# Mixture of experts by token: gate products on two pairs of sequences, and a new order of the first projections

## The edit

The mixture is now computed with tokens on the partitions: the f16 parts of the normalised x are the stationary operand, four experts' weights (128x512) the moving one, and a bank holds the products of one sequence with four experts. All 20 experts are split. VectorE multiplies two of the four sequences with their gates and adds them straight into x or, for odd experts, into a second sum (`half`); ScalarE multiplies those of the other two sequences and GpSimd adds them. The bias is one fp32 matmul with the transposed gates. `mixed` counts the steps of VectorE, `behind(k)` waits until all but the last k are done. The loops over the groups are unrolled. At the start the keys of group 0 are projected and stacked before the queries, x is loaded in two parts, and ScalarE scales the query weights.

```diff
+EQ = 4
+EQUADS = E // EQ
+    def behind(self, k):
+        self.eng.wait_ge(self.sem, self.n - k)
...
+        WH = [Qst[2][:, k, :] for k in range(4)] + [Kst[2][:, 0, :]]
+        SB = [EF[0:2], EF[2:4], EF[4:6], EF[0:2], [Oraw[:, k, :] for k in range(2)]]
+        VBANKS, SBANKS = [(PA0, PA1), (PB0, PB1)], [PO1, PO0]
...
# ScalarE
+            def scaled_products(g, k):
+                for i in range(2):
+                    act.wait_ge(S["act_ps"], 10 * g + 2 * k + i + 1)
+                    if k == 3:
+                        act.wait_ge(S["mix_add"], 8 * g + i + 1)
+                    elif g > 0 and k == 4:
+                        act.wait_ge(S["x2_ready"], g)
+                    elif g > 0:
+                        act.wait_ge(S["mix_add"], 8 * (g - 1) + (6, 2, 4)[k] + i + 1)
+                    for j in range(EQ):
+                        last = nc.scalar.activation(SB[k][i][:, j * D:(j + 1) * D], SBANKS[i][:, j * D:(j + 1) * D], ACT.Identity,
+                                                    scale=G4[g % 2][:, 2 + i, EQ * k + j:EQ * k + j + 1])
+                    last.then_inc(S["act_mixed"], 1)
+            def mix_group(g):
+                gates, inputs = g + 1 < GROUPS, g + 2 < GROUPS
+                act.wait_ge(S["gates_done"], g + 1)
+                scaled_products(g, 0)
+                if gates:
+                    inputs_high(g + 1)
+                    gate_exp(g + 1)
+                scaled_products(g, 1)
+                if inputs:
+                    ln_norm(g + 2, g + (LN2 + 2), "t2_ps", g + 2)
+                if not gates:
+                    ln_norm(0, LN3, "t2_ps", GROUPS)
+                scaled_products(g, 2)
+                if inputs:
+                    gate_input(g + 2)
+                scaled_products(g, 3)
+                scaled_products(g, 4)
+                if inputs:
+                    gate_gelu(g + 2)
+                if gates:
+                    gates_by_expert(g + 1)
+                else:
+                    linear_t(0, 1)
...
# GpSimd, in mix_group(g)
+                for k in range(1, EQUADS):
+                    for i in range(2):
+                        pool.wait_ge(S["act_mixed"], 10 * g + 2 * k + i + 1)
+                        if k > 1:
+                            pool.wait_ge(S["mix_add"], 8 * g + 2 * (k - 2) + i + 1)
+                        g_.tensor_tensor(SB[k][i], SB[k][i], SB[k - 1][i], ALU.add).then_inc(S["mix_add"], 1)
+                pool.wait_ge(S["mix_add"], 8 * g + 8)
+                step(g_.tensor_tensor(Oraw[:, :, 0:2 * D], Oraw[:, :, 0:2 * D], Oraw[:, :, 2 * D:4 * D], ALU.add))
+                step(g_.tensor_tensor(Oraw[:, :, 0:D], Oraw[:, :, 0:D], Oraw[:, :, D:2 * D], ALU.add))
+                pool.wait_ge(S["y_mixed"], mixed(g, 1) + 1)
+                late = X[:, g * GB + 2:g * GB + GB, :]
+                g_.tensor_tensor(late, late, Oraw[:, :, 0:D], ALU.add).then_inc(S["x2_ready"], 1)
...
# VectorE
+            def mix_pair(g, k):
+                dve.wait_ge(S["vec_ps"], EQUADS * g + k + 1)
+                for j in range(EQ):
+                    for b, ps in enumerate(VBANKS[(EQUADS * g + k) % 2]):
+                        if k == 2 and j == 0:
+                            mix.settle()
+                        elif mix.n > 3:
+                            mix.behind(3)
+                        to = half[g % 2][:, b, :] if j % 2 else X[:, g * GB + b, :]
+                        product, gate = ps[:, j * D:(j + 1) * D], G4[g % 2][:, b, EQ * k + j:EQ * k + j + 1]
+                        if k == 0 and j == 1:
+                            mix.later(v.tensor_scalar_mul(to, product, gate))
+                        else:
+                            mix.later(v.scalar_tensor_tensor(to, product, gate, to, ALU.mult, ALU.add))
+            STAGES = {0: (5, 6), 1: (7, 8, 9), 2: (10, 11), 3: (12, 13, 14, 15)}
+            def mix_group(g):
+                dve.wait_ge(S["gates_done"], g + 1)
+                for k in range(EQUADS):
+                    mix_pair(g, k)
+                    if k == 0 and g > 0:
+                        add_half(g - 1, 8)
+                    if k == 1:
+                        add_bias(g)
...
+                    if g + 1 < GROUPS:
+                        for stage in STAGES.get(k, ()):
+                            gate_stage(g + 1, stage)
+                    if k == 0:
+                        if g + 2 < GROUPS:
+                            ln_stats(g + 2, g + (LN2 + 2))
...
# TensorE
+            def products(g, k, b, ps):
+                own = XH[g % 2][:, cols_of(b)]
+                mm(ps[:, :], own, WH[k], start=True, stop=False)
+                mm(ps[:, :], own, WL[k], start=False, stop=False)
+                return mm(ps[:, :], XL[g % 2][:, cols_of(b)], WH[k], start=False, stop=True)
+            def for_vector(g, k):
...
+                d = EQUADS * g + k
+                if d >= 2:
+                    pe.wait_ge(S["y_mixed"], mixed(*divmod(d - 2, EQUADS)))
+                for b, ps in enumerate(VBANKS[d % 2]):
+                    last = products(g, k, b, ps)
+                last.then_inc(S["vec_ps"], 1)
+            def for_scalar(g, k):
+                for i in range(2):
+                    if g or k:
+                        pe.wait_ge(S["act_mixed"], 10 * g + 2 * k + i - 1)
+                    products(g, k, 2 + i, SBANKS[i]).then_inc(S["act_ps"], 1)
+            def mix_group(g):
...
+                for_vector(g, 0)
...
+                for_scalar(g, 0)
+                if g > 0:
+                    transpose_gates(g)
+                for_vector(g, 1)
+                if gates:
+                    gate_logits(g + 1)
+                for_scalar(g, 1)
+                weighted_bias(g)
+                for_vector(g, 2)
+                for_scalar(g, 2)
+                for_vector(g, 3)
+                if inputs:
+                    gate_transposes(g + 2)
...
+                for_scalar(g, 3)
+                if inputs:
+                    gate_hidden(g + 2)
+                for_vector(g, 4)
+                for_scalar(g, 4)
...
# TensorE, start
+            pe.wait_ge(S["w_keys"], W_OWN)
+            keys(0)
             pe.wait_ge(S["normed"], 1)
             transposes(M0, xn, "xnT_ps")
-            pe.wait_ge(S["w_attn"], W_ATTN)
             queries(0)
-            keys(0)
```

More of the change, by code:

```diff
@@ L128, in build @@
         red = sb("red", [T, GB])
[L129 to L136, removed]
+        G4 = [sb(f"G4{u}", [T, GB, EPAD]) for u in range(2)]
+        half = [sb(f"half{u}", [T, 2, D]) for u in range(2)]
+        GTr = sb("GTr", [128, T])
+        WH = [Qst[2][:, k, :] for k in range(4)] + [Kst[2][:, 0, :]]
+        WL = [Kst[2][:, k, :] for k in range(1, 4)] + [Qst[0][:, k, :] for k in range(2)]
+        XH = [Qst[0][:, 2, :], Kst[0][:, 0, :]]
+        XL = [Qst[0][:, 3, :], Kst[0][:, 1, :]]
+        EF = [Eq[k][:, :, :].rearrange("d i t -> d (i t)") for k in range(6)]
+        SB = [EF[0:2], EF[2:4], EF[4:6], EF[0:2], [Oraw[:, k, :] for k in range(2)]]
         scratch = [XN2T[:, k * W:(k + 1) * W] for k in range(6)]
@@ L253, in stack, with stack_keys @@
                 sp.dma_start(dst[u][:, q, :], src[32 * q:32 * q + 32, :, :]).then_inc(STACKED[u][q], 16)
+            def stack_keys(n):
+                sp.wait_ge(S["k_hi"], n + 1)
+                sp.wait_ge(S["k_lo"], n + 1)
+                for q in range(QUADS):
+                    stack(Kst, KS[0], n % BUFS, q)
             for n in range(-1, GROUPS + 1):
@@ L269, in _ @@
                         stack(Qst, QS[0], (n + 1) % BUFS, q)
[L270 to L273, removed]
+                    if n >= 0:
+                        stack_keys(n + 1)
                 if n >= 0 and n + 2 < GROUPS:
@@ L315, in _ @@
         def _(act):
[L316 to L319, removed]
+            for j, dst, src, bias, done in ((1, Wk0, "WkT0", "bk0", "w_keys"), (0, Wq0, "WqT0", "bq0", "w_queries"),
+                                            (2, Wv0, "WvT0", "bv0", "w_values")):
+                act.dma_start(dst[:, :], a[src]).then_inc(S[done], 16)
+                act.dma_start(cols[:, j:j + 1], column(bias)).then_inc(S[done], 16)
+            scale_q = float(1.0 / np.sqrt(np.float32(HD)))
             def parts_read(u, count):
@@ L346, in gate_input @@
                 act.wait_ge(S["t2_ps"], n + 1)
-                nc.scalar.copy(group(XN2T, n, W), M0[:, :]).then_inc(S["t2_ready"], 1)
+                nc.scalar.activation(group(XN2T, n, W), M0[:, :], ACT.Copy, scale=SCALE1).then_inc(S["t2_ready"], 1)
             def gate_gelu(n):
@@ L354, in gate_gelu @@
                     act.wait_ge(S["log_ps"], n)
-                nc.scalar.activation(hT[0:HID, :], M0[0:HID, :], ACT.Gelu, bias=bg1[:, :]).then_inc(S["hid_ready"], 1)
+                nc.scalar.activation(hT[0:HID, :], M0[0:HID, :], ACT.Gelu, bias=bg1[:, :],
+                                     scale=1 / SCALE1).then_inc(S["hid_ready"], 1)
             def gate_exp(n):
```

(215 more changed lines are left out.)

150 lines of the change are left out of this document (52 added, 98 removed).

## What the kernel has to compute

```python
# layer 1: x = x + tanh(g0) * attention(queries=layernorm(x), keys=values=ctx)
# layer 2: x = x + tanh(g1) * moe(layernorm(x))
h = gelu(xf @ wg1 + bg1)
probs = softmax((h @ wg2 + bg2)[:, :20])
top_vals, top_idx = top_k(probs, 2)
gates = zeros((N, 20)); gates[n, top_idx[n]] = top_vals[n]
y = 0
for e in range(20):
    y = y + gates[:, e, None] * (xf @ We[e] + be[e])
# layers 3 and 4: linear attention, and a network of signs
```

## Where the time went without the edit

| | |
|---|---|
| time, median of 3 runs | 688.29 us (687.77 to 691.2) |
| profiled execution | 685.73 us, span 683.8 us |
| busy, share of the span | PE 82%, DVE 76%, ACT 59%, POOL 56% |
| mean granted TensorE clock | 0.934 of full speed |
| ScalarE's conversions to f16 in the mixture (L499) | 128, 616 and 616 ns each |
| GpSimd's subtractions in the mixture (L763) | 128, 1158 and 1156 ns each |

### Its profile

One profiled execution on the slowest core, in us unless ns is written; L12 is line 12 of the kernel. 1 busy time (PEld: TensorE's weight loads), 2 busy tenths in 40 slices (PEclk: granted clock), 3 DMA queues, 4 the chain that ended last, 5 costly groups with the idle time before them and its releaser, 6 DMA issues. The chain is left out here.

```text
span 683.8 us, 17400 instructions
## 1 busy us (share of the span) xinstructions
PE 561.7 (82%) x6074; PEld 314.9 (46%) x6090; DVE 520.1 (76%) x1220; ACT 403.0 (59%) x768; POOL 385.6 (56%) x541
## 2 busy tenths in 40 slices
PE   3578788888667799899899989577788886899996
PEld 1345565555544333434434323245555554455554
DVE  3577778767547689889889788469979998676754
ACT  3347768777575556656656544466656665365652
POOL 6445655656458477777777778357756676101000
PEclk9978999999666999999999999889988999899999
DMA  6382333311010000000000000233323330000001
GB/s 173 92 191 70 81 81 82 75 30 46 1 35 1 0 1 2 0 0 0 0 0 0 0 1 0 56 89 81 87 49 77 74 86 10 0 21 26 25 22 32
DMA packets 30153, 29.00 MB, mean 42 GB/s; under 512 B 4179, under 2 KB 26625, under 8 KB 30097
## 3 DMA queue, kind: packets, MB, share of 16 engines
q1 hardware_dynamic: 28256, 25.84, 15.2%
q0 software_dynamic: 976, 2.21, 1.4%
q10 hardware_dynamic: 864, 0.20, 0.2%
HBM read 9.10 MB, written 2.10 MB: 16 GB/s over the span
## 5 line engine op out<-in xcount | busy, mean ns | idle before, releaser
L742 POOL TENSOR_SCALAR_AFFINE_SELECT Eq<-Eq 128x512 f32<-128x512 f32 x128 | 78.6, 638 | 74.2 <-ACT Eq L437 74.1
L763 POOL TENSOR_TENSOR QS<-Eq,QS 128x512 f16<-128x512 f32 x64 | 72.9, 1158 | 39.3 <-ACT QS L499 39.1
L437 ACT ACTIVATE Eq<-PB 128x512 f32<-128x512 f32 x128 | 69.7, 601 | 32.9 <-PE PB L1348 32.6
L925 DVE TENSOR_REDUCE rowmax<-PA 128x4 f32<-128x512 f32 x86 | 57.1, 685 | 31.9 <-PE PA L1339 18.6
L763 POOL TENSOR_TENSOR KS<-Eq,KS 128x512 f16<-128x512 f32 x64 | 73.0, 1156 | 12.7 <-ACT KS L499 12.0
L663 POOL TENSOR_TENSOR rstd<-veps,halfneg 128x4 f32<-128x4 f32 x33 | 33.4, 1014 | 77.7 <-DVE veps L828 77.7
L499 ACT CAST QS<-Eq 128x512 f16<-128x512 f32 x64 | 38.7, 616 | 53.2 <-DVE Eq L1058 46.2
L333 ACT ACTIVATE xn<-X,shift,rstd 128x128 f32 (+1 forms) x132 | 54.1, 483 | 14.5 <-POOL shift L665 14.4
L1058 DVE TENSOR_TENSOR Eq<-XN2T,PB 128x512 f32<-128x512 f32 x80 | 53.6, 678 | 9.0 <-PE PB L1515 6.0
L1058 DVE TENSOR_TENSOR Eq<-XN2T,PA 128x512 f32<-128x512 f32 x80 | 53.6, 677 | 8.2 <-PE PA L1515 8.2
L1381 PE MATMUL PO<-Eq,Vpad 128*32 128x128 f32 x1024 | 48.0, 306 | 11.7 <-ACT Oraw L422 7.7
(11 more groups left out here) (272 smaller groups left out, 1629.3 us busy)
## 6 DMA issues: line engine op xcount, KB each, us to landing
Qst<-QS SPq DMA_DIRECT2D x64, 128.0 KB, 2.7
Kst<-KS SPq DMA_DIRECT2D x64, 128.0 KB, 2.7
ctxg<-in_ctxT SPq DMA_DIRECT2D x17, 256.0 KB, 3.0
out_x<-X SPq DMA_DIRECT2D x8, 256.0 KB, 2.3
We<-in_We POOLq DMA_DIRECT2D x1, 1280.0 KB, 10.8
X<-in_x SPq DMA_DIRECT2D x1, 512.0 KB, 4.5
Qst<-mT SPq DMA_DIRECT2D x32, 8.0 KB
k<-in_k POOLq DMA_DIRECT2D x1, 256.0 KB, 4.3
```

The source lines that it names most:

```text
L437: nc.scalar.activation(Eq[c % NE][:, :, :].rearrange("s q t -> s (q t)"), PB[c % 2][:, :], ACT.Exp)\
L742: g_.affine_select(out=Eq[c % NE][:, :, :], in_=Eq[c % NE][:, :, :], compare_op=ALU.is_ge, fill=0.0, base=0, pattern=[[0, QUADS], [1, T]], ...
L763: g_.tensor_tensor(xs_lo[e % SPAN], xs[e % 4], xs_hi[e % SPAN], ALU.subtract).then_inc(S["xs_low"], 1)
L925: v.reduce_max(rowmax[:, b, i, :], PA[c % 3][:, :].rearrange("t (q s) -> t q s", q=QUADS), AX.X)\
```

## Timing with the edit

Run time went down by 3.4%.

The changed kernel takes 664.12 us (median of 4 runs, 663.56 to 668.18) against 688.03 us for the kernel before (4 runs): a ratio of 0.966, 95% interval 0.961 to 0.972. It is faster by 24 us. The profiled execution took 664.20 us with a span of 662.2 us; before, the span was 683.8 us. Busy shares after: PE 81%, DVE 77%, ACT 62%, POOL 52%. The mean granted TensorE clock went from 0.934 to 0.912.

The account below looks back on a forecast made before the run. ScalarE was to bound the mixture at 22.5 us a group: 6 x 22.5 + 2 x 19 = 173, with hand-overs 176 against 203 us. With 3 us from the start, 688.3 leaves 658; cheaper ScalarE operations made it 655 us (636 to 676).

Parts of the forecast that it names:

- VectorE's 20 multiplications of 0.68 us become 40 short ones: Mixture, per group: 20 multiplications of 0.678 us (13.6 us) leave VectorE, 40 operations on 128x128 tiles at 0.28 us come.
- the way to slower: Mixture: small operations on both engines take 0.50 us, both need 27 us a group, about 700 us; slower by over 0.5%: 0.07.
- ScalarE becomes the bound, at 22.5 us a group, with 0.41 us for each of its 40 operations: Mixture, per group: ScalarE's 15.9 us, less 9.9 for conversions, plus 40 x 0.41, gives 22.5 us, the bound.
- VectorE needs 18.8 us a group: Mixture: VectorE's 22.8 us, less 13.6, less 2 for gates' parts, plus 0.4 for second sum, plus 40 x 0.28.
- Hand-overs cost 3 us in all: Mixture, whole stage: hand-overs between engines raise the sum from 173 to 176 us.
- The last two groups take 19 us each: Mixture's end: the last two groups prepare no later inputs and need about 19 us each on ScalarE.
- The start brings 3 us: First projections: keys go before the normalised x, so group 0's last stacking transfers, issued at 18.99 us, start about 3 us earlier.

## Looking back

### Why the prediction was right in direction, and on the wrong engine

Forecast were 655 us (636 to 676); measured were 664.1 us, a gain of 24 us where 33 were forecast. The main cause of the gain is shown by the two traces: the mixture takes 188 in place of 209 us. Of these, 12.6 us come in the last group (28.7 to 16.2 us), where VectorE no longer waits for the gate spreads and the split, the transposes and the copy behind the last multiplication are gone; 5.7 us come in groups 1 to 5 together, and 3.1 us in the first.

That the time fell into the range is partly luck. A group was forecast at 22.5 us and took 23.9 us, but ScalarE's work was put 5.3 us a group too high and VectorE's 3.1 us too low.

- *VectorE's 20 multiplications of 0.68 us become 40 short ones.* Right: these cost 0.26 us each, 10.4 us a group (0.28 had been estimated, and 0.50 in the way to slower, which did not come).
- *ScalarE becomes the bound, at 22.5 us a group, with 0.41 us for each of its 40 operations.* This step failed. The 0.41 us came from operations that read SBUF and took a scale and a bias by partition. The new ones read PSUM and take a scale alone, and cost 0.27 us; the prediction had said that they may be cheaper and allowed 3 us for it in the whole kernel. ScalarE is busy 17.2 us of a group of 23.9. With one operation of ScalarE in place of four, which cut its work by 4.5 us a group, the steady groups kept their length (71.6 us for three, against 71.7).
- *VectorE needs 18.8 us a group.* This is the step that set the size: VectorE bounds the group at 23.9 us and is busy for 21.9 us of them. The sum took the work of the kernel before, less the 20 multiplications and an estimated 2 us for the gates' three parts. Two of its terms were mis-sized. The multiplications were taken off at 13.6 us, the sum of their recorded durations; these overlap what follows, a multiplication cost 0.60 us from start to start, and so only 12 us went. And the 18 gate operations that stayed were left at their old cost, 6.5 us a group, but took 9.1 us: GpSimd's new additions run just when VectorE makes the gates, and operations with two inputs in SBUF wait for them, 1.2 us for one that takes 0.24 us alone. With GpSimd's additions cut to four columns they took 4.3 us, which is 4.8 of the 6.0 us that a group lost; it took 17.9 us, and the kernel 619.7 us. The trace before the change already had signs of it, means of 0.5 to 0.7 us for operations of 0.24 us and up to 1.19 us for a cast of 0.20 us; GpSimd was costed as an engine off the path, with room to spare, and not for what it does to VectorE. The Trainium skill, "SBUF — State Buffer", section "SBUF: two separate sides", states that VectorE and GpSimd share a pair of ports to SBUF, which a GpSimd operation, or a VectorE operation with two SBUF inputs or in a mode that uses two ports, holds for the whole instruction while the other is blocked. By that rule, the trace agrees: the long operations end 0.10 us behind GpSimd's, while beside GpSimd reductions with one SBUF input keep 0.23 to 0.24 us, and multiplications of a PSUM with an SBUF input at most 0.35 us. One SBUF input is not always safe, as the casts of the kernel before show; in which mode they ran is not shown by any view.
- *Hand-overs cost 3 us in all.* Too few. VectorE waits 1.3 us in a steady group for TensorE, most of it for the logits. TensorE waits twice around the gates' transposition (1.26 us busy in 5 us); in the 8 us behind that the granted clock was 0.61 and then 0.54, for the most part the lower of its levels of 1.2 and 2.4 GHz. With 18 unused matmuls a group in those waits the clock stayed at 2.4 GHz, VectorE's wait vanished, and the kernel took 650.8 us.
- *The last two groups take 19 us each.* Half right: the last took 16.2 us, less than forecast, and the one before it 25.8 us. That one still makes the gates of the last, and four of the eight memsets of Vpad run in it now.
- *The start brings 3 us.* The first reduction did come 2.9 us earlier and the attention ended 5.3 us earlier, but the mixture's first operation came 0.7 us later: VectorE waits 5.9 us there for the first products, which stand behind the last output transposes and a projection in TensorE's order and run at 0.43 us a matmul. Before, the gate spreads had been issued ahead. That this order is the cause was read from the trace and not tried. With the new start alone the kernel took 682.8 us against 686.05 for the kernel before, with an interval that holds no change.

### What to carry to other kernels

An engine with idle time is not free: when work is moved to GpSimd, look at which VectorE operations read two inputs from SBUF, or cast from SBUF to SBUF, at that time, and compare one operation's duration at rest and beside GpSimd. A duration taken from another line is only good if that line reads from the same memory with the same operands. When an operation is taken off a sum of busy time, what goes is its time from start to start, not its recorded duration (0.60 and 0.68 us here). When the sum of a whole stage is forecast, cost the first and the last turn apart from the steady one; here the last turn held more than half of the mixture's gain.

### What the runs showed of the hardware

- A VectorE operation of 80 columns with two SBUF inputs went from 0.24 to 1.31 us beside GpSimd's additions of 1.26 us; its 128x128 multiplications with one input in PSUM and one in SBUF stayed at 0.35 us or less. In the kernel before, a cast of 80 columns from fp32 to bf16 with its one input in SBUF went from 0.20 to 1.19 us beside GpSimd's subtractions of 1.16 us.
- Useless work made the kernel faster: 18 extra matmuls a group kept the granted clock at 1.00 in place of 0.86 over three groups, and a group went from 23.9 to 22.9 us.
- The gate operations, on 80 columns at most, took 9.1 us of a steady group of 23.9 us beside GpSimd's additions. With these cut to four columns they took 4.3 us and the group 17.9 us.
